# Attention by levels with experts beside it: value exchange in three transfers, reordered first body, longer expert loop, moved seam

### Which function is being tuned?

```python
# attention branch, per batch (8 heads)
q, k, v = x @ Wq.T, x @ Wk.T, x @ Wv.T
G   = cumsum(-softplus(x @ Wg.T + bg))             # gates
lam = softplus(x @ Wdl.T + Lparam)                 # level values, (t, h, level)
A   = (q k^T / sqrt(128)) * exp(G_t - G_s) * lam[t, h, level(t - s)]   # s <= t
att = layernorm((A v) @ Wo.T + x) * ln_g + ln_b
# expert branch: each row goes to the best of 8 experts
xn  = x * rsqrt(mean(x*x) + eps) * rms_w
out = (silu(xn @ W1[e] + b1[e]) @ W2[e] + b2[e]) * softmax(xn @ gate_w.T)[e]
```

### What does the change do?

- `value_rows`: the level values are written and read back as two transfers each, one for the high and one for the low half, with a semaphore for each and for the gates; the first write follows the high half, not the low one. The DRAM layout puts the half outermost.
- Small first loads (`ident`, `gate`, `rmsw`, `wlog`, `zbias`) go from SP's queue to ACT's; the row tiles 4 to 15 are loaded ahead of the first values; memsets are cut to ten early and five late ones, that of `p2` is GpSimd's.
- Body 0 has its own order on TensorE, ScalarE and VectorE; the row statistics of tiles 4 to 15 come ahead of it.
- The moments of rows come in two pieces on VectorE, the rows' normalising in three on ScalarE.
- `staggered` repeats 16 tiles in one pass of the loop instead of 4.
- Seam: VectorE's `statistics(HALF - 1)` goes to the start of the expert loop; TensorE's first half of the scores and of U go ahead of the last tile's projection; ScalarE's copy `u_out(b, 1)` goes ahead of `out_rstd` in body 16, which leaves the loop. One operation less in the sort.

```diff
+FIRST_BESIDE = ["U0", "U1", "GT", "U2", "U3", "Z0", "Z1", "T", "Z2", "Z3", "DL"]   # rounds_of(0)
+TILES = 16
 # staggered
-            start, end = NS, (ST - NS) // NS * NS
+            start, end = NS, NS + (ST - 2 * NS) // TILES * TILES
-            with eng.Fori(start // NS, end // NS) as i:
-                for q in range(NS):
-                    step(NS * i + q, q, False)
+            with eng.Fori(0, (end - start) // TILES) as i:
+                for q in range(TILES):
+                    step(TILES * i + (start + q), (start + q) % NS, False)
 # SP
-        v_dram = nc.dram_tensor("values_by_level", (TW, NPL, VC, TP), F16, kind="Internal").ap()
+        v_dram = nc.dram_tensor("values_by_level", (NPL, TW, VC, TP), F16, kind="Internal").ap()
             tiles(0)
-            for dst, name in ((ident[:], "c_ident"), (gate[:, 0:E], "gate"), (rmsw[:], "rmsw")):
-                sp.dma_start(dst, a[name]).then_inc(gate_in, 16)
-            for dst, name in ((wlog, "wlog"), (zbias, "zbias")):
-                sp.dma_start(dst[:], a[name]).then_inc(wlog_in, 16)
             columns(0)
...
+            tiles(1)
             def value_rows(c):
+                def write(p):
+                    sp.dma_start(v_dram[p].rearrange("q v t -> v q t"), p2[:, :, p, :]).then_inc(vsent[p], 16)
+                def read(p):
+                    sp.wait_ge(vsent[p], 16 * c + 16)
+                    sp.dma_start(val[p * VR // NPL:(p + 1) * VR // NPL].rearrange("r h t -> r (h t)"),
+                                 v_dram[p].rearrange("q (l h) t -> (q l) (h t)", h=H)).then_inc(vrows, 16)
+                sp.wait_ge(vhigh_done, c + 1)
+                write(0)
                 sp.wait_ge(part_step, c + 1)
-                sp.dma_start(v_dram.rearrange("q p v t -> v (q p) t"), p2[:].rearrange("v q p t -> v (q p) t")).then_inc(vsent, 16)
+                write(1)
                 sp.wait_ge(gpart_step, NGS * c + NGS)
-                sp.dma_start(g_dram.rearrange("p h t -> h p t"), pg[GP:ZR]).then_inc(vsent, 16)
+                sp.dma_start(g_dram.rearrange("p h t -> h p t"), pg[GP:ZR]).then_inc(gsent, 16)
                 if not (isinstance(c, int) and c == 0):
                     sp.wait_ge(arg_full, 3 * c)
-                sp.wait_ge(vsent, 32 * c + 32)
-                sp.dma_start(val[0:VR].rearrange("r h t -> r (h t)"),
-                             v_dram.rearrange("q p (l h) t -> (q p l) (h t)", h=H)).then_inc(vrows, 16)
+                read(0)
+                read(1)
+                sp.wait_ge(gsent, 16 * c + 16)
                 sp.dma_start(val[VR:GR, :, 0:T], g_dram).then_inc(vrows, 16)
...
             sp.wait_ge(mn_full, 4)
-            tiles(1)
 # TensorE, body
-                scores(b, k, 0, first, (0,))
-                r_u(b, k, (0,))
+                if not seam:
+                    scores(b, k, 0, first, (0,))
+                    r_u(b, k, (0,))
...
                 if first:
                     router(3)
-                else:
-                    weigh(b, 0, first, first_heads)
+                    scores(b, k, 2, first)
+                    turn_logits(3)
+                    weigh(b, 0, first)
+                    r_z(b, kn, (0, 1))
+                    r_turn(b, "T", b + 2)
+                    r_z(b, kn, (2, 3))
+                    weigh(b, 1, first, first_heads)
+                    r_logits(b, "DL", k, "T")
+                    weigh(b, 1, first, last_heads)
+                    return
 # TensorE, experts, project
+                    if isinstance(k, int) and k == 0:
+                        pe.wait_ge(ln_step, 4 * HALF - 3)
+                    if isinstance(k, int) and k == ST - 1:
+                        pe.wait_ge(xT_done, ST)
+                        scores(HALF, 0, 0, False, (0,))
+                        r_u(HALF, 0, (0,))
 # ScalarE
+            for dst, name in ((gate[:, 0:E], "gate"), (rmsw[:], "rmsw"), (ident[:], "c_ident")):
+                act.dma_start(dst, a[name]).then_inc(gate_in, 16)
+            for dst, name in ((wlog, "wlog"), (zbias, "zbias")):
+                act.dma_start(dst[:], a[name]).then_inc(wlog_in, 16)
 # ScalarE, body
+                if isinstance(b, int) and b == HALF:
+                    u_out(b, 1)
                 if not first:
                     out_rstd(b - 1)
-                u_out(b, 1)
+                if not (isinstance(b, int) and b == HALF):
+                    u_out(b, 1)
 # VectorE, body
                 if not first:
-                    statistics(b - 1)
+                    if not seam:
+                        statistics(b - 1)
...
-                if stats and not first:
-                    row_stats(b + 2, FIRST + STEP * b, STEP)
+                moments_of_rows = row_stats(b + 2, FIRST + STEP * b, STEP) if stats and not first else iter(())
+                next(moments_of_rows, None)
 # VectorE, experts
+                for k in range(2):
+                    rows_turned(k, k)
+                    scale_rows(k + 2, k + 2)
+                statistics(HALF - 1)
-                staggered(((-1, output), (3, later(scale_rows)), (2, rows_turned)), dve)
+                staggered(((-1, output), (3, later(scale_rows, 4)), (2, later(rows_turned))), dve)
 # VectorE, start
+            dve.wait_ge(x_in[0], 16)
+            whole(row_stats(0, 0, EARLY))
+            split_weights()
             centre_gate()
...
+            dve.wait_ge(x_in[1], 16)
+            whole(row_stats(1, EARLY, FIRST - EARLY))
             body(0, 0, first=True, stats=True, sorting=sorting)
```

More of the change, by code:

```diff
@@ L67 @@
 ST = NT + E
-CONSTS = 17
+CONSTS, LATE = 10, 5
 FIRST, STEP, EARLY = 16, 4, 4
@@ L94, in level_constants @@
             for l in range(LV):
-                m[(q * NPL + p) * LV + l] = (d[q] >= 0) & (lvl[q] == l)
+                m[(p * TW + q) * LV + l] = (d[q] >= 0) & (lvl[q] == l)
     m[VR:GR] = np.array([G_SCALE, 1.0, 1.0])[:, None]
@@ L103, in level_constants @@
         "c_before": bf16_bits(np.triu(np.ones((P, P), np.float32), 1)), "c_all": bf16_bits(np.ones((P, P), np.float32)),
-        "c_eid": bf16_bits(np.tile(np.arange(E, dtype=np.float32), (P, 1))), "c_kP": np.tile(P * np.arange(NT, dtype=np.float32), (P, 1)),
+        "c_eid": bf16_bits(np.tile(np.arange(E, dtype=np.float32) / E, (P, 1))), "c_kP": np.tile(P * np.arange(NT, dtype=np.float32), (P, 1)),
         "c_tile": np.tile(np.arange(ST, dtype=np.float32), (P, 1)),
@@ L224, in build, with later @@
         ybank = [acc[:, 2, :], misc[:, 2, 0:D]]
-        def later(stage):
+        def later(stage, first=2):
             def run(k, q):
-                if not (isinstance(k, int) and k < 2):
+                if not (isinstance(k, int) and k < first):
                     stage(k, q)
@@ L254, in rounds_of @@
                 return PREPARE
+            if isinstance(b, int) and b == 0:
+                return FIRST_BESIDE
             if isinstance(b, int) and b == NB - 1:
@@ L323, in build @@
         const_set = sem("const_set")
+        late_set = sem("late_set")
+        p2_set = sem("p2_set")
         gate_scaled = sem("gate_scaled")
@@ L372, in build @@
         gpart_step = sem("gpart_step")
-        vsent = sem("vsent")
+        vsent = [sem(f"vsent{p}") for p in range(NPL)]
+        gsent = sem("gsent")
         vrows = sem("vrows")
@@ L421, in build @@
         W_IN = 7 * 16
-        VROWS = 32
+        VROWS = 48
         @block.sync
@@ L488, in value_rows @@
             def value_rows(c):
+                def write(p):
[6 more added lines that the diff above has]
+                write(0)
                 sp.wait_ge(part_step, c + 1)
-                sp.dma_start(v_dram.rearrange("q p v t -> v (q p) t"), p2[:].rearrange("v q p t -> v (q p) t")).then_inc(vsent, 16)
+                write(1)
                 sp.wait_ge(gpart_step, NGS * c + NGS)
-                sp.dma_start(g_dram.rearrange("p h t -> h p t"), pg[GP:ZR]).then_inc(vsent, 16)
+                sp.dma_start(g_dram.rearrange("p h t -> h p t"), pg[GP:ZR]).then_inc(gsent, 16)
                 if not (isinstance(c, int) and c == 0):
                     sp.wait_ge(arg_full, 3 * c)
-                sp.wait_ge(vsent, 32 * c + 32)
-                sp.dma_start(val[0:VR].rearrange("r h t -> r (h t)"),
-                             v_dram.rearrange("q p (l h) t -> (q p l) (h t)", h=H)).then_inc(vrows, 16)
+                read(0)
+                read(1)
+                sp.wait_ge(gsent, 16 * c + 16)
                 sp.dma_start(val[VR:GR, :, 0:T], g_dram).then_inc(vrows, 16)
-            sp.wait_ge(const_set, CONSTS)
+            sp.wait_ge(p2_set, 1)
             value_rows(0)
             sp.wait_ge(mn_full, 4)
-            tiles(1)
             columns(2)
@@ L748, in body @@
                     router(3)
-                else:
-                    weigh(b, 0, first, first_heads)
+                    scores(b, k, 2, first)
[8 more added lines that the diff above has]
+                    return
```

(115 more changed lines are left out.)

### Where does the old version spend its time?

The page is one execution under the profiler, slowest core; times in us unless marked ns, Lnnn a source line. Parts: engine busy times, 40 slices in busy tenths (PEclk is TensorE's granted clock), DMA queues, the critical chain, the costliest instruction groups (busy, mean ns, idle before and its releaser), DMA issues.

```text
span 773.3 us, 23837 instructions
## 1 busy us (share of the span) xinstructions
PE 737.4 (95%) x6939; PEld 670.7 (87%) x6940; DVE 559.4 (72%) x1315; ACT 548.5 (71%) x1643; POOL 498.3 (64%) x906
## 2 busy tenths in 40 slices
PE   5888999999999999999999999899999999999996
PEld 4677888888888899899999999799998999999995
DVE  5658998788888878855445553778778877787765
ACT  4677788888888887755555556577777777777664
POOL 1213448777777777447777775377777777777684
PEclk9999999999999999999999999999999999999999
DMA  6775446433333332232222221233333333333332
GB/s 243 250 201 138 111 113 178 123 113 109 116 109 109 110 90 85 79 104 71 68 67 68 66 69 41 56 90 101 91 88 92 92 94 103 98 88 101 99 111 60
DMA packets 104874, 81.11 MB, mean 105 GB/s; under 512 B 9480, under 2 KB 94973, under 8 KB 104323
## 3 DMA queue, kind: packets, MB, share of 16 engines
q1 hardware_dynamic: 100739, 72.11, 33.1%
q0 software_dynamic: 4096, 8.53, 3.7%
HBM read 45.74 MB, written 34.86 MB: 104 GB/s over the span
## 4 chain that ended last, share of the span: by engine, by line
PE 74%; DMA 9%; DVE 9%; ACT 3%; issue 3%; SPq 1%; DVEq 0%; ACTq 0%
PE acc L716 16%; PE arg L781 9%; PE misc L582 6%; PE arg L688 6%; PE misc L584 6%; PE misc L583 6%; DMA gates_by_part<-pg 5%; PE sc L582 5%; PE sc L584 4%; PE sc L583 4%; PE acc L791 4%; PE misc L791 4%; DMA val<-gates_by_part 4%; ACT expo L937 2%; DVE att L1168 1%
## 5 line engine op out<-in xcount | busy, mean ns | idle before, releaser
L937 ACT ACTIVATE expo<-arg,negG 128x128 f32<-128x128 f32 x768 | 208.4, 383 | 55.2 <-PE arg L688 53.2
L716 PE MATMUL acc<-u,att 128*128 128x128 f32 x1536 | 189.6, 277 | 0.1
L716 PEld LDWEIGHTS acc<-u,att 128*128 128x128 f32 x1536 | 179.3, 192 | 0.6 <-ACT logit L888 0.4
L1168 DVE TENSOR_TENSOR att<-sc,expo 128x512 f32<-128x512 f32 x192 | 123.3, 683 | 14.3 <-ACT expo L937 8.3
L1006 ACT ACTIVATE att<-arg,b1t 128x128 f32<-128x128 f32 x288 | 82.0, 368 | 61.3 <-PE arg L781 61.3
L847 ACT CAST z_p<-misc 128x512 fp32r<-128x512 f32 x128 | 75.0, 586 | 51.3 <-PE misc L584 43.6
L1121 DVE TENSOR_TENSOR z_p<-misc,z_p 128x512 fp32r<-128x512 f32 x128 | 85.2, 685 | 18.2 <-ACT z_p L847 17.9
L1444 POOL TENSOR_TENSOR idle<-idle 1x1 f32<-1x1 f32 x194 | 39.3, 203 | 90.9 <-ACT rstd L855 42.4
L582 PE MATMUL sc<-z_p,xT_p 128*128 128x512 f32 x192 | 82.3, 429 | 0.1
L688 PEld LDWEIGHTS arg<-val,level 117*128 117x128 f16 x2144 | 65.7, 97 | 17.1 <-issue 16.7
L781 PE MATMUL arg<-att,w1cur 128*128 128x128 f32 x576 | 77.3, 277 | 1.2
(11 more groups left out here) (169 smaller groups left out, 1663.7 us busy)
## 6 DMA issues: line engine op xcount, KB each, us to landing
values_by_level<-p SPq DMA_DIRECT2D x32, 435.4 KB
val<-values_by_level SPq DMA_DIRECT2D x32, 435.4 KB
rows_by_slot<-rowst SPq DMA_DIRECT2D x4, 1188.0 KB, 8.0
xs<-rows_by_slot SPq DMA_DIRECT2D x72, 66.0 KB, 1.8
y_by_slot<-got SPq DMA_DIRECT2D x72, 64.0 KB, 1.6
out<-base SPq DMA_DIRECT2D x32, 128.0 KB, 1.9
w<-in_xT SPq DMA_DIRECT2D x2, 1024.0 KB, 8.3
wstage<-in_w SPq DMA_DIRECT2D x1, 2048.0 KB, 9.6
```

The costliest lines, as they stand in the source:

```text
L716: mm = nc.tensor.matmul(acc[:, qt, :], att[:, n, h, :], u[:, ks, h * D:(h + 1) * D], start=(h == 0 and n < 2), stop=(h == H - 1 and n != 1))
L937: ins = nc.scalar.activation(expo[:, m, h, :].rearrange("p (a c) -> p a c", a=2), arg[:, :, h, :], ACT.Exp, bias=negG[:, k, ks, h:h + 1])
L1168: nc.vector.tensor_tensor(att[:, n, 4 * half:4 * half + 4, :], sc[:, half], expo[:, m, 4 * half:4 * half + 4, :], ALU.mult).then_inc(mult_ ...
```

### How fast was the old version?

| | |
|---|---|
| median of 3 runs | 781.32 us (778.93 to 781.65) |
| profiled execution, its own time | 775.29 us |
| its span, first to last instruction | 773.3 us |
| mean granted TensorE clock | 0.993 |
| PE busy | 737.4 us (95%), 6939 matmuls |
| PEld busy | 670.7 us (87%) |
| DVE / ACT / POOL busy | 559.4 / 548.5 / 498.3 us |
| chain that ended last | PE 74%, DMA 9%, DVE 9%, ACT 3%, issue 3% |

### What was expected?

TensorE was taken as the bound, busy 737.4 of 773.3 us, so only idle time and slow stretches could be won. 2 + 1.5 + 2.7 + 3.4 + 3.5 = 13.1 us, from 781.3 to about 768 us; 761 to 776 in 8 cases of 10.

### Did it help?

The kernel now needs 1.3% less time.

| | before | changed |
|---|---|---|
| median | 780.12 us (776.18 to 781.65, 4 runs) | 769.97 us (769.68 to 770.38, 4 runs) |
| profiled execution, its span | 773.3 us | 767.9 us |

The ratio is 0.9872, with a 95% interval of [0.9845, 0.9898]: 1.3% faster. The profiled execution of before took 775.29 us, 4.8 us less than its median, so the two traces show only 5.4 of the 10.2 us. The kernel before spreads over 5.5 us, the changed one over 0.7 us.

A forecast was written before the change was run, and what follows sets the result against it.

The forecast's parts named there:

- Seam: Change from first half to body 16: statistics moved into the expert loop, ScalarE's copy ahead of the deviation; 3.5 us gained.
- Expert loop: Weight loads idle in issue, 0.28 us for each of 16 passes; with 4 passes 12 edges go, 3.4 us gained.
- Bodies that wait for values: Bodies at 125 to 252 us: an earlier first write hides most of 3.2 us of waits for values and gates; 2.7 us.
- Start: Before the first body: column load behind one load instead of six starts some 2 us sooner; 2 us gained for the start.
- First bodies: From 34 to 125 us: reordered first body takes 1.5 us of TensorE's 4.0 us wait for turned rows' low halves.
- The way to a slower kernel: Two more transfers in each of 31 bodies lengthen the DRAM chain 1 us everywhere: about 802 us; slower given 0.03.

### Why the prediction came out near, and where its steps failed

The main cause of the gain is that TensorE no longer stands still at three places: at the seam, at the turns of the expert loop, and in the bodies that waited for values from DRAM. With the moved seam and the longer loop alone the kernel took 771.7 us against 779.1; with the split exchange alone, 770.9 against 775.4. Against these 7.4 and 4.5 us stands a loss at the start: with the five small loads back on SP's queue the changed kernel took 766.4 us instead of 770.0. The three sum to 8.4 us of gain where 10.2 were measured; the other 1.8 us are not accounted for, and the median of the kernel before was 775.4, 779.1 and 780.1 us in its three sets of runs.

The prediction was 768 us, from a sum of five terms of 13.1 us; 769.97 was measured, a gain of 10.2. Three terms held in mechanism, and two went the other way. That the total is near is partly luck: what the three gained beyond their forecast made up for a part of two losses that were forecast as gains.

- **Seam, 3.5 us predicted.** Body 16 went from 22.7 to 17.3 us. Of these 5.4 us, 1.4 us (477.48 to 478.88 us in the trace) is work that moved into the last expert tile, so 4.0 us were gained. The mechanism was right: the statistics no longer stood ahead of ScalarE's copy of U. The 3.5 us were read from the chain, though, and TensorE itself had waited only 2.3 us for that copy, until 488.11 us. From 488.9 to 492.3 us its granted clock was 0.50, the lower of its two levels. In the changed kernel both are gone: the granted clock from 475 to 490 us was 1.00 after and 0.96 before, and from 490 to 500 us 1.00 and 0.89. By an estimate from these shares (0.04 of 15 us and 0.11 of 10 us) the lower level took 1.7 us, which with the 2.3 makes up the 4.0; the prediction did not have this part.
- **Expert loop, 3.4 us predicted.** With 4 tiles in one pass again instead of 16, and all else of the change kept, the kernel took 3.7 us more in the trace and 4.4 us more in time. The term was read from idle weight loads (4.5 us over 16 turns) and was right.
- **Bodies that wait for values, 2.7 us predicted.** The mechanism was right. The size came from one execution of the kernel before that was faster than its median. The way from the low half's end through DRAM has 8.87 us before it stops TensorE; as one exchange it took 9.0 to 10.8 us, different from body to body. The split alone gained 4.5 us, and taking it out of the changed kernel cost 11 us (12.7 us between the two traces, of which 8.7 lie in bodies 2 to 15). Over bodies 2 to 14 the way added up to 120.6, 123.4 and 124.9 us in the three traces with one transfer and to 115.1 to 117.2 us in the five with two. That the 4.8 us between the profiled execution of before and its median lie in these bodies fits this spread, but was not seen: no trace of a median execution of the kernel before was taken, and with the split alone the times still spread over 4.2 us.
- **Start, 2 us gain predicted, 3.6 us lost.** The failed step is "one load ahead of it instead of six should start it some 2 us sooner". The column load did start sooner (1.30 instead of 3.74 us, and it landed at 7.6 instead of 8.6), but it was no longer what the routing product waited for. The small loads, now on ScalarE's queue and issued beside over 4 MB of large loads, landed late: the 64 KB identity 7.0 us after its issue instead of 2.4, the last small one 9.1 us after. VectorE, which now splits the routing weights ahead of the gate's centring, waits for all of them first, so the product began at 12.48 us instead of 8.75. The Trainium skill's page "DMA: Bandwidth & Descriptors", section "Issuing engines are not separate DMA queues", states that transfers started by different engines run on the same 16 DMA engines and interleave; the trace agrees with its 9.1 us. With those loads back ahead of the column load, the first body began at 27.5 us, which is where it began before the change: the rest of the new start gained nothing on balance. The split itself helped there: the changed kernel and two others that share its start began their first body at 30.8 to 31.2 us, and with one transfer again it began at 32.6. By these traces the new order and the loads ahead of the first values lost about as much; no run took them apart.
- **First bodies, 1.5 us gain predicted, 0.7 us lost (bodies 0 and 1 took 28.2 and 21.8 us instead of 27.9 and 21.3).** In the five traces with the reordered first body these two took 50.0 to 52.4 us, in the three without it 47.4 to 49.9. The failed step is "the reordered first body should take 1.5 us of this". The wait for the turned rows' low halves did shrink, from 4.0 to 1.1 us, but a wait of 4.1 us for GpSimd's staged rows is new, since ScalarE now normalises the first rows later (from 50.7 us, 19.5 us after the first `arguments`; before, from 39.7 us, 12.0 us after). It is a wait that moved, not one that went: all of TensorE's waits from 34 to 125 us came to 8.8 us before and 8.5 after. The reordering was not run alone.
- **The way to a slower kernel, the two more transfers lengthening every body.** It did not come: from body 17 on every kernel, with one transfer or two, runs at 17.9 us per body but for single ones.

The prediction put the rows and moments in pieces at nothing. In the traces they make the low halves of bodies 2 to 14 ready 2.4 us later in all, and with them whole again bodies 2 to 15 took 2.8 us less and the wait for values was gone. The time, 767.9 us on a chip where the kernel before took 775.4, does not show whether the kernel as a whole gains.

### What carries over to other kernels?

When a loop runs through DRAM, write down how long that way may be before it stops the engine that bounds the loop, and compare more than one execution with it: with one transfer the way was 9.0 to 10.8 us where 8.87 were free, it changed from body to body, and the one profile of the kernel before was 4.8 us faster than its median. Moving the small loads to another engine's queue let the column load issue 2.4 us sooner here, but the last of them landed 9.1 us after its issue, among over 4 MB of large loads; what the first product needs should be issued ahead of those. At a change of stage, ask which copy frees the bank that the bounding engine wants next, and keep all else behind it.

### What did the runs show that I had not expected?

- Half the bytes did not halve a transfer: from the end of the low half to the landing, the last write of the split exchange took 4.3 us, the single one 5.2 and 5.3 us in the bodies shown, for 217.7 and 435.4 KB.
- A load of 0.4 KB took 9.1 us to land, beside the large loads of the start.
- The runs of the changed kernel spread over 0.7 us and with its exchange made one again over 4.5 us; but the split exchange alone, in the kernel before, left a spread of 4.2 us. What else makes the time change from run to run was not looked for.
- A turn of the expert loop cost TensorE 0.31 us, where its idle weight loads had shown 0.28.
